# A graph layer's two sums stay in SBUF for its gated update, which runs tile by tile

## Chip, cores, metric

The kernel is one program on one core of one Trainium2 chip. The metric is the device time of one execution in microseconds (us). The median of three runs before the change is 10552.48 us (10541.03 to 10554.78).

Five engines run side by side and meet at semaphores: TensorE (PE in the profile, with its weight loads as PEld), VectorE (DVE), ScalarE (ACT), GpSimd (POOL) and SyncE (SP), which here only issues DMAs. Matmul results land in PSUM, eight banks of 512 float32 columns in each of 128 partitions, and are read from there by VectorE and ScalarE.

## Reference, cut to what matters

Four layers follow each other on 6250 nodes of 256 features and 200000 edges. The change is in the first, a gated graph layer:

```python
def _L0_gnn_ref(feat, src, dst, iw, ow, ...):
    h = (feat - mean) * jax.lax.rsqrt(var + EPS) * gamma + beta
    feat_in = h @ W_in + b_in
    feat_out = h @ W_out + b_out
    a_in = jax.ops.segment_sum(feat_in[src] * iw[:, None], dst, num_segments=N)
    a_out = jax.ops.segment_sum(feat_out[dst] * ow[:, None], src, num_segments=N)
    a = jnp.concatenate((a_in, a_out), axis=1)
    i_i, i_n = jnp.split(a @ W_x2i + b_x2i, 2, axis=1)
    h_i, h_n = jnp.split(h @ W_h2h, 2, axis=1)
    input_gate = jax.nn.sigmoid(i_i + h_i)
    new_gate = jnp.tanh(i_n + h_n)
    return new_gate + input_gate * (h - new_gate)
...
x = x + _L0_gnn_ref(_layernorm(x, axis=-1), src, dst, ...)
x = x + _L0_ffn_ref(_layernorm(x, axis=-1)[None], ...)[0]
```

So per node: two sums of 256 features each (`a_in`, `a_out`), a product of the 768 values (sums and `h`) with a 768 x 512 weight, two gates, a mix with `h`, a residual add to `x`, and the row norm that the next layer reads.

## The kernel before, in words

The program is a row of stages that run one after the other. Each stage allocates its tiles and semaphores, writes out a program for each engine, and ends with a barrier of all engines; what passes from stage to stage lies in DRAM. Nodes are kept as `TILES` = 49 tiles of `P` = 128 rows, and many stages work in `BLOCKS` = 7 blocks of `BT` = 7 tiles.

Three stages matter here.

- `expand_stage` is untouched, but it holds a loop of the form that the change brings: for each of 49 tiles TensorE transposes the next tile (L1112), multiplies the present one (L1123) and adds a bias row by a matmul of one partition (L1124), with two PSUM banks for each.
- `pair_stage` forms the two sums in SBUF, `acc_in` and `acc_out`, 128 x 49 x 256 float32 each. VectorE adds every product from PSUM into them (L1306). At its end SP writes both to DRAM, `a_in` (L1261) and `a_out` (L1263), and waits until they have landed; then comes the barrier.
- `update_stage` reads them back a block at a time. SP first loads the weights `w` and bias `b` (L1387 to L1389) and block 0 of `a_in`, `a_out`, `h` and `x` (through `load_block`, L1359). For each block TensorE transposes 42 squares of 128 x 128 into PSUM (L1421), four to a bank; ScalarE copies the banks to `aT` (L1442); TensorE then runs seven tiles of six 512-column products each (L1428), and VectorE adds the bias from PSUM (L1458). When all seven are done ScalarE applies Sigmoid and Tanh to the whole block (L1446, L1447), VectorE does five wide steps over 1792 columns (L1465 to L1469) and the row norm (`RowNorm.on_vector`, L120 to L132, with a Sqrt on ScalarE, L138), and SP stores `x1` and `y1` (L1398, L1399).

`a_in`, `a_out`, `h`, `x`, `aT`, `gate` and `y` have one buffer each in `update_stage`. SP therefore loads the next block's sums once the present block is transposed, its `h` only after the first wide step has read the present one (`step`), and its `x` only after the stores have landed (`written`). The order on each engine is that of the text: within a block transposes, products, gates, mix, norm.

A float32 product appears as two TensorE passes in the trace, so the 294 products of L1428 are 588 rows; a transpose is one.

After the update, `moe_stage` begins with SP's load of its weights (L1509).

Of the kernel before, what the change touches and what calls it, by code (L numbers as in the profile page):

```python
# [100 lines left out]
class RowNorm:  # L101
# [14 lines left out]
    def on_vector(self, dve, i, tile):  # L116

        nc = self.nc
        for j in range(BT):
            ins = nc.vector.bn_stats(self.stats[:, j, :], tile(j))  # L120
        ins.then_inc(self.stats_done, 1)
        dve.wait_ge(self.stats_done, i + 1)
        hold(dve)
        for j in range(BT):
            ins = nc.vector.bn_aggr(self.mv[:, j, :], self.stats[:, j, :])
        ins.then_inc(self.mv_done, 1)
        dve.wait_ge(self.sd_done, i + 1)
        nc.vector.reciprocal(self.rstd[:, :, :], self.sd[:, :, :]).then_inc(self.rstd_done, 1)
        dve.wait_ge(self.rstd_done, i + 1)
        hold(dve)  # L130
        for j in range(BT):
            ins = nc.vector.tensor_scalar(tile(j), tile(j), self.mv[:, j, 0:1], self.rstd[:, j, :],  # L132
                                          ALU.subtract, ALU.mult)
        ins.then_inc(self.done, 1)
# [1078 lines left out]
def pair_stage(nc, K, kept, feat_in, sent_rows, a_in, a_out):  # L1213
# [5 lines left out]
    with stage(nc, "pair") as s:  # L1219
        acc_in, acc_out = s.sb("acc_in", [P, TILES, DIM]), s.sb("acc_out", [P, TILES, DIM])  # L1220
# [5 lines left out]
        kept_loaded, cleared, indexed, picked, summed_in, summed_out, added_in, added_out, written = (  # L1226
            s.sem(n) for n in ("kept_loaded", "cleared", "indexed", "picked", "summed_in", "summed_out", "added_in",
                               "added_out", "written"))
# [17 lines left out]
        def _(sp):  # L1246
# [120 lines left out]
def update_stage(nc, K, x, h, a_in, a_out, w_x2i, b_x2i, w_h2h, x1_out, y1_out):  # L1367

    with stage(nc, "upd") as s:
# [9 lines left out]
        w_loaded, loaded, x_loaded, transposed, aT_ready, product, biased, gates, step, written = (  # L1379
            s.sem(n) for n in ("w_loaded", "loaded", "x_loaded", "transposed", "aT_ready", "product", "biased", "gates",  # L1380
                               "step", "written"))
        block = s.block()
        n_banks = -(-KT * BT // 4)

        @block.sync
        def _(sp):
            sp.dma_start(w[:, 0:4, :], w_x2i.rearrange("(k p) n -> p k n", p=P)).then_inc(w_loaded, 16)  # L1387
            sp.dma_start(w[:, 4:6, :], w_h2h.rearrange("(k p) n -> p k n", p=P)).then_inc(w_loaded, 16)
            sp.dma_start(b[:, :], row_bc(b_x2i)).then_inc(w_loaded, 16)  # L1389

            def turn(i, last=False):
                if not last:
                    sp.wait_ge(transposed, (i + 1) * n_banks)
                    load_block(sp, (a_in, a_out), srcs[0:2], i + 1, loaded)
                    sp.wait_ge(step, i * 5 + 1)
                    load_block(sp, (h,), srcs[2:3], i + 1, loaded)
                sp.wait_ge(norm.done, i + 1)
                sp.dma_start(tiles_of(x1_out)[:, bass.ds(i * BT, BT), :], xb[:, :, :]).then_inc(written, 16)  # L1398
                sp.dma_start(tiles_of(y1_out)[:, bass.ds(i * BT, BT), :], y[:, :, :]).then_inc(written, 16)  # L1399
                if not last:  # L1400
                    sp.wait_ge(written, 32 * i + 32)
                    load_block(sp, (x,), (xb,), i + 1, x_loaded)

            load_block(sp, (a_in, a_out, h), srcs, 0, loaded)
            load_block(sp, (x,), (xb,), 0, x_loaded)
            with sp.Fori(0, BLOCKS - 1) as i:
                turn(i)
            turn(BLOCKS - 1, last=True)
            sp.wait_ge(written, 32 * BLOCKS)

        @block.tensor
        def _(pe):
            pe.wait_ge(w_loaded, 48)
            with pe.Fori(0, BLOCKS) as i:
                pe.wait_ge(loaded, 48 * i + 48)
                for n in range(n_banks):

                    pe.wait_ge(aT_ready, i * n_banks + n + 1)
                    for m in range(4 * n, min(4 * n + 4, KT * BT)):
                        j, k = divmod(m, KT)  # L1420
                        ins = nc.tensor.transpose(K.ps[n % 4][:, (m % 4) * P:(m % 4 + 1) * P],  # L1421
                                                  srcs[k // 2][:, j, (k % 2) * P:(k % 2 + 1) * P], K.ident[:, :])
                    ins.then_inc(transposed, 1)
                pe.wait_ge(aT_ready, (i + 1) * n_banks + 4)
                for j in range(BT):
                    pe.wait_ge(biased, i * BT + j + 1)
                    for k in range(KT):
                        ins = nc.tensor.matmul(K.ps[4 + j % 2][:, :], aT[:, KT * j + k, :], w[:, k, :],  # L1428
                                               start=(k == 0), stop=(k == KT - 1))
                    ins.then_inc(product, 1)  # L1430

        @block.scalar
        def _(act):
            act.sem_inc(aT_ready, 4)
            with act.Fori(0, BLOCKS) as i:

                act.wait_ge(biased, i * BT + 2)
                hold(act)
                for n in range(n_banks):
                    act.wait_ge(transposed, i * n_banks + n + 1)  # L1440
                    width = min(4, KT * BT - 4 * n)
                    nc.scalar.activation(aT[:, 4 * n:4 * n + width, :],  # L1442
                                         K.ps[n % 4][:, 0:width * P].rearrange("p (m q) -> p m q", q=P),
                                         ACT.Copy).then_inc(aT_ready, 1)
                act.wait_ge(biased, (i + 1) * BT + 2)
                nc.scalar.activation(gate[:, :, 0:DIM], gate[:, :, 0:DIM], ACT.Sigmoid).then_inc(gates, 1)  # L1446
                nc.scalar.activation(gate[:, :, DIM:], gate[:, :, DIM:], ACT.Tanh).then_inc(gates, 1)  # L1447
                norm.on_scalar(act, i)

        @block.vector  # L1450
        def _(dve):
            dve.wait_ge(w_loaded, 48)
            dve.sem_inc(biased, 2)  # L1453

            def turn(i, first=False):
                for j in range(BT):
                    dve.wait_ge(product, i * BT + j + 1)
# [993 lines left out]
```

## Time and profile before

| | before |
|---|---|
| median of three runs | 10552.48 us |
| lowest and highest run | 10541.03 and 10554.78 us |
| the profiled execution: time | 10573.15 us |
| the profiled execution: span | 10571.2 us |
| mean granted TensorE clock | 0.895 |
| PE busy | 7495.2 us (71%) |
| DVE busy | 5890.2 us (56%) |
| POOL busy | 5133.7 us (49%) |
| ACT busy | 3270.9 us (31%) |
| HBM read and written | 1058.00 and 604.22 MB |

The profiled execution has a time of its own, 1.95 us more than its span; durations below come from it alone. Busy shares are means over stages that are bound by different things, so a change in one stage has to be read from that stage's stretch of the span. Here that stretch runs from the last addition of the pair stage (5610.81 us) to the first DMA of the next layer (6101.53 us). In a timeline row stand the start, the duration, the engine, the line and operation, its tiles, and in square brackets the idle time of the engine before it with what ended it. Rows that follow each other without a gap are merged, with their count.

### The profile page before, as it was taken

What the parts mean: (1) busy time and instruction counts of PE and PEld (TensorE: products, weight loads), DVE (VectorE), ACT (ScalarE), POOL (GpSimd) and SP (SyncE); (2) the same over time, 40 slices, a digit from 0 to 9 for tenths busy, and PEclk for the clock granted to TensorE, in tenths of its full rate; (3) what the DMA queues carried; (4) which work ended last, traced back from release to release, by engine and by line L of the source; (5) the groups of instructions that cost most, each with busy time, mean ns of one, the idle gap of its engine ahead of it and who ended that gap; (6) DMA issues with size and microseconds to landing.
All of it is one profiled execution on the core that took longest, in us unless ns stands there. A gap on an engine that the chain in (4) does not pass through costs nothing. (4 is left out here: it accounts for less than half of the span.)

```text
span 10571.2 us, 142702 instructions
## 1 busy us (share of the span) xinstructions
PE 7495.2 (71%) x31009; PEld 5316.2 (50%) x31010; DVE 5890.2 (56%) x13972; ACT 3270.9 (31%) x9514; POOL 5133.7 (49%) x5015
## 2 busy tenths in 40 slices
PE   2718888888885777777775789976777677763294
PEld 1205555555553656556553356645555555553163
DVE  5864444444443666666662333338888888875313
ACT  2305555555553000000001222215555555541120
POOL 0006666666665777777770000007777777760000
PEclk9759999999997999999997889989999999996597
DMA  6205555555554666666665210135665655673202
GB/s 209 98 35 184 176 184 180 181 178 181 181 179 155 210 203 203 207 204 204 204 196 146 76 48 30 36 115 186 189 192 187 190 187 187 190 170 104 85 28 87
DMA packets 765194, 1634.73 MB, mean 155 GB/s; under 512 B 227248, under 2 KB 422948, under 8 KB 712476
## 3 DMA queue, kind: packets, MB, share of 16 engines
q0 software_dynamic: 241680, 687.07, 21.8%
q1 hardware_dynamic: 457277, 682.48, 19.3%
q10 hardware_dynamic: 66164, 264.33, 6.6%
q8 instruction: 30, 0.49, 0.0%
q14 instruction: 43, 0.35, 0.0%
HBM read 1058.00 MB, written 604.22 MB: 157 GB/s over the span
## 5 line engine op out<-in xcount | busy, mean ns | idle before, releaser
L1762 POOL DMA_INDIRECT msg_got<-up,msg_index x1664 | 1836.3, 1104 | 2036.5 <-DVE msg_index L1774 1536.0
L883 POOL DMA_INDIRECT sent_rows<-exp_second_half x1664 | 1627.3, 978 | 1693.9 <-ACT exp_second_half L1048 1253.4
L1273 POOL DMA_INDIRECT pair_got<-feat_in,pair_index x1664 | 1657.9, 996 | 552.4 <-issue 462.4
L1860 PE MATMUL psum<-msg_first,msg_same 128*128 128x256 f32 x3328 | 1101.3, 414 | 731.5 <-DVE msg_second L1799 706.5
L1841 ACT ACTIVATE msg_xsh<-msg_got,msg_row 128x64 f32<-128x64 f32 x4992 | 1236.9, 334 | 1164.8 <-DMA msg_got<-up,msg_index 1112.6
L1349 PE MATMUL psum<-pair_got,pair_pick_in 128*128 128x256 f32 x3328 | 894.8, 416 | 554.3 <-DMA pair_got<-feat_in,pair_index 553.6
L1860 PEld LDWEIGHTS psum<-msg_first,msg_same 128*128 128x128 f32 x3328 | 640.2, 202 | 977.8 <-DVE msg_acc L1806 827.4
L1860 PE MATMUL psum<-msg_second,msg_same 128*128 128x256 f32 x3328 | 1051.7, 399 | 0.0
L1349 PEld LDWEIGHTS psum<-pair_got,pair_pick_in 128*128 128x128 f32 x3328 | 652.8, 204 | 767.5 <-DMA pair_got<-feat_in,pair_index 680.9
L1146 PE MATMUL psum<-exp_fo,exp_second_half 128*128 x3328 | 932.9, 406 | 37.7 <-issue 24.5
L572 DVE TENSOR_TENSOR prep_first_half<-psum,exp_second_half 125x512 f32<-125x512 f32 x800 | 553.3, 692 | 712.6 <-PE psum L496 707.3
L1340 PE MATMUL psum<-pair_sent,pair_pick_out 128*128 128x256 f32 x3328 | 813.9, 389 | 74.3 <-DVE pair_pick_out L1298 74.3
L1048 ACT ACTIVATE exp_second_half<-psum,exp_second_half 128x256 f32<-128x256 f32 x1664 | 697.6, 471 | 430.4 <-PE psum L1146 429.8
L496 PE MATMUL psum<-exp_second_half,prep_first_half 64*125 64x256 f32 x3200 | 577.5, 438 | 278.2 <-DVE prep_first_half L572 277.6
L1146 PEld LDWEIGHTS psum<-exp_fo,exp_second_half 128*128 128x128 f32 x3328 | 613.4, 201 | 266.0 <-issue 213.5
L1340 PEld LDWEIGHTS psum<-pair_sent,pair_pick_out 128*128 128x128 f32 x3328 | 655.0, 197 | 177.0 <-DVE pair_pick_out L1298 68.6
L1860 PEld LDWEIGHTS psum<-msg_second,msg_same 128*128 128x128 f32 x3328 | 675.1, 203 | 105.1
L1442 ACT ACT_TABLE_LOAD x7 | 9.0, 1283 | 2296.5 <-DVEq L1453 2295.7
L1306 DVE TENSOR_TENSOR pair_acc_out<-pair_acc_out,psum 128x256 f32 x832 | 347.3, 417 | 443.1 <-issue 427.9
L496 PEld LDWEIGHTS psum<-exp_second_half,prep_first_half 64*125 64x125 f32 x3200 | 243.5, 187 | 606.6 <-DVE prep_first_half L572 325.0
L1294 DVE TENSOR_SCALAR pair_pick_in<-count,pair_local_all,pair_ids 128x128 f32<-128x128 f32 x1664 | 470.9, 362 | 98.9 <-PE psum L1340 57.6
L953 DVE TENSOR_TENSOR exp_second_half<-exp_second_half,base 128x4 f32 (+1 forms) x416 | 67.3, 162 | 787.6 <-DMA exp_second_half<-records 512.1
(383 smaller groups left out, 11393.7 us busy)
## 6 DMA issues: line engine op xcount, KB each, us to landing
pair_sent<-sent_rows SPq DMA_DIRECT2D x208, 1056.0 KB, 5.4
msg_row<-edge_w SPq DMA_DIRECT2D x832, 264.0 KB, 3.0
edge_w<-prep_first_half ACTq DMA_DIRECT2D x200, 1031.2 KB
sent_rows<-exp_zero SPq DMA_DIRECT2D x101, 264.0 KB, 4.8
sent_rows<-exp_second_half POOLq DMA_INDIRECT x1664
pair_got<-feat_in,pair_index POOLq DMA_INDIRECT x1664
msg_got<-up,msg_index POOLq DMA_INDIRECT x1664, 3.2
rows_dst<-in_edge_rows POOLq DMA_DIRECT2D x4, 4687.5 KB, 38.9
```

What stands on the lines that cost most here:

```text
L496: ins = self.nc.tensor.matmul(self.weight_part[0:EP, n, :], self.hid3[k % 2][C * n:C * n + C, p * EP:(p + 1) * EP], self.m4[C * n:C * n + ...
L572: self.nc.vector.tensor_tensor(self.out[k % self.OUT][:, 2 * p:2 * p + 2, 0:DIM].rearrange("p n (a d) -> p n a d", d=C), self.weight_part[ ...
L883: nc.gpsimd.indirect_dma_start(out=sent_rows[:, :], out_offset=bass.IndirectOffsetOnAxis(ap=place_i[:, h % RECS, c:c + 1], axis=0), in_=ou ...
L1048: nc.scalar.activation(out_row[:, h % RING, c, 0:DIM], K.ps[2 + p][:, m * DIM:(m + 1) * DIM], ACT.Copy, scale=rec[:, h % RECS, c, R_OW:R_O ...
L1146: ins = nc.tensor.matmul(K.ps[2 + p][:, m * DIM:(m + 1) * DIM], whichT[:, h % 2, c * P:(c + 1) * P], fo[:, where[p], :], start=True, stop= ...
L1273: nc.gpsimd.indirect_dma_start(out=got[:, QUAD * h + c, :], out_offset=None, in_=feat_in[:, :], in_offset=bass.IndirectOffsetOnAxis(ap=ind ...
L1294: TS(pick_in[:, h % 2, c, :], K.count[:, 0:P], local_all[:, slot], ids[:, slot, 1], ALU.is_equal, ALU.mult)
L1340: ins = nc.tensor.matmul(K.ps[4 + (2 * h + p) % 4][:, 0:DIM], pick_out[:, h % 2, c, :], sent[:, h // 2, h % 2 * QUAD + c, 0:DIM], start=(m ...
L1349: ins = nc.tensor.matmul(K.ps[(2 * h + p) % 4][:, 0:DIM], pick_in[:, h % 2, c, :], got[:, QUAD * h + c, :], start=(m == 0), stop=(m == 1))
L1762: nc.gpsimd.indirect_dma_start(out=got[:, QUAD * h + c, :], out_offset=None, in_=table[:, :], in_offset=bass.IndirectOffsetOnAxis(ap=index ...
L1841: ins = nc.scalar.activation(xsh[:, h % 2, c, a, :], got[:, QUAD * h + c, C * (a + 1):C * (a + 2)], ACT.Copy, scale=row[:, h, c, DIM + SH1 ...
L1860: ins = nc.tensor.matmul(K.ps[(2 * h + p) % 8][:, 0:DIM], same[:, h % 2, c, :], terms.rearrange("p k d -> p (k d)"), start=(n == 0 and k = ...
```

## The change

The two sums are allocated in a stage of their own, `sums`, around `pair_stage` and `update_stage`. `pair_stage` no longer writes them out. `update_stage` transposes straight out of them, and later writes the mixed value and the norm into `acc_in` and the new `x` into `acc_out`, from where they are stored. `h` and `x` get two block buffers each; `aT`, `gate`, the PSUM of the transposes (two banks for each of two tiles) and that of the products get two tile buffers each. All engines' programs are written out over 49 tiles: each starts the next tile before it finishes the present one.

```diff
-def pair_stage(nc, K, kept, feat_in, sent_rows, a_in, a_out):
+def pair_stage(nc, K, kept, feat_in, sent_rows, acc_in, acc_out):
...
-        acc_in, acc_out = s.sb("acc_in", [P, TILES, DIM]), s.sb("acc_out", [P, TILES, DIM])
...
             laps(sp, turn)
-            sp.wait_ge(added_in, CHUNKS // 2)
-            sp.dma_start(tiles_of(a_in), acc_in[:, :, :]).then_inc(written, 16)
-            sp.wait_ge(added_out, CHUNKS // 2)
-            sp.dma_start(tiles_of(a_out), acc_out[:, :, :]).then_inc(written, 16)
-            sp.wait_ge(written, 32)
...
-def update_stage(nc, K, x, h, a_in, a_out, w_x2i, b_x2i, w_h2h, x1_out, y1_out):
+def update_stage(nc, K, x, h, acc_in, acc_out, w_x2i, b_x2i, w_h2h, x1_out, y1_out):
...
-        srcs = [s.sb(n, [P, BT, DIM]) for n in ("a_in", "a_out", "h")]
-        xb = s.sb("x", [P, BT, DIM])
-        aT = s.sb("aT", [P, KT * BT, P])
-        gate = s.sb("gate", [P, BT, 2 * DIM])
-        y = s.sb("y", [P, BT, DIM])
+        hb, xb = s.sb("h", [P, 2, BT, DIM]), s.sb("x", [P, 2, BT, DIM])
+        aT = s.sb("aT", [P, 2, KT, P])
+        gate = s.sb("gate", [P, 2, 2 * DIM])
...
         def _(sp):
+            load(0)
             sp.dma_start(b[:, :], row_bc(b_x2i)).then_inc(w_loaded, 16)
+            load(1)
+            for i in range(BLOCKS):
+                here = slice(i * BT, (i + 1) * BT)
+                if i + 2 < BLOCKS:
+                    sp.wait_ge(step, (i + 1) * BT * LINKS)
+                    load(i + 2)
                 sp.wait_ge(norm.done, i + 1)
+                sp.dma_start(tiles_of(x1_out)[:, here, :], acc_out[:, here, :]).then_inc(written, 16)
+                sp.dma_start(tiles_of(y1_out)[:, here, :], acc_in[:, here, :]).then_inc(written, 16)
...
         def _(pe):
+            def turn(t):
+                if t % BT == 0:
+                    pe.wait_ge(h_loaded[t // BT % 2], 16 * (t // BT // 2 + 1))
+                if t >= 2:
+                    pe.wait_ge(aT_ready, t - 1)
+                for k in range(KT):
+                    tile = (acc_in[:, t, :], acc_out[:, t, :], hb[:, t // BT % 2, t % BT, :])[k // 2]
+                    ins = nc.tensor.transpose(K.ps[2 * (t % 2) + k // 4][:, (k % 4) * P:(k % 4 + 1) * P],
+                                              tile[:, (k % 2) * P:(k % 2 + 1) * P], K.ident[:, :])
+                ins.then_inc(transposed, 1)
+
+            turn(0)
             pe.wait_ge(w_loaded, 48)
+            for t in range(TILES):
+                if t + 1 < TILES:
+                    turn(t + 1)
+                pe.wait_ge(aT_ready, t + 1)
+                if t >= 2:
+                    pe.wait_ge(biased, t - 1)
+                for k in range(KT):
+                    ins = nc.tensor.matmul(K.ps[4 + t % 2][:, :], aT[:, t % 2, k, :], w[:, k, :],
+                                           start=(k == 0), stop=(k == KT - 1))
+                ins.then_inc(product, 1)
...
         def _(act):
+            act.dma_start(w[:, 0:4, :], w_x2i.rearrange("(k p) n -> p k n", p=P)).then_inc(w_loaded, 16)
+            act.dma_start(w[:, 4:6, :], w_h2h.rearrange("(k p) n -> p k n", p=P)).then_inc(w_loaded, 16)
+
+            def evict(t):
+                act.wait_ge(transposed, t + 1)
+                if t >= 2:
+                    act.wait_ge(product, t - 1)
+                turned = K.psum[:, 2 * (t % 2):2 * (t % 2) + 2, :].rearrange("p b n -> p (b n)")[:, 0:KT * P]
+                nc.scalar.activation(aT[:, t % 2, :, :].rearrange("p k q -> p (k q)"), turned, ACT.Copy).then_inc(aT_ready, 1)
+
+            evict(0)
+            for t in range(TILES):
+                if t + 1 < TILES:
+                    evict(t + 1)
+                act.wait_ge(biased, t + 1)
+                nc.scalar.activation(gate[:, t % 2, 0:DIM], gate[:, t % 2, 0:DIM], ACT.Sigmoid).then_inc(gates, 1)
+                nc.scalar.activation(gate[:, t % 2, DIM:], gate[:, t % 2, DIM:], ACT.Tanh).then_inc(gates, 1)
+                if t % BT == 0 and t:
+                    norm.on_scalar(act, t // BT - 1)
+            norm.on_scalar(act, BLOCKS - 1)
...
         def _(dve):
+            def bias(t):
+                dve.wait_ge(product, t + 1)
+                if t >= 2:
+                    dve.wait_ge(step, (t - 1) * LINKS)
+                TT(gate[:, t % 2, :], K.ps[4 + t % 2][:, :], b[:, :], ALU.add).then_inc(biased, 1)
+
+            def mix(t):
+                i, j = divmod(t, BT)
+                link = Chain(dve, step, t * LINKS)
...
+                y, x1 = acc_in[:, t, :], acc_out[:, t, :]
+                link(TT(y, hb[:, i % 2, j, :], new, ALU.subtract))
+                link(TT(y, y, keep, ALU.mult))
+                link(TT(y, y, new, ALU.add))
+                link(TT(x1, xb[:, i % 2, j, :], y, ALU.add))
+                norm.take_stats(j, x1)
+                if j == BT - 1:
+                    norm.take_moments(dve, i)
+
+            def apply(i):
+                norm.apply_to(dve, i, lambda j: acc_out[:, i * BT + j, :], lambda j: acc_in[:, i * BT + j, :])
+
+            for t in range(TILES):
+                bias(t)
+                if t % BT == 1 and t > BT:
+                    apply(t // BT - 1)
+                if t:
+                    mix(t - 1)
+            mix(TILES - 1)
+            apply(BLOCKS - 1)
...
+        with stage(nc, "sums") as s:
+            acc_in, acc_out = s.sb("acc_in", [P, TILES, DIM]), s.sb("acc_out", [P, TILES, DIM])
+            pair_stage(nc, K, kept, feat_in, sent_rows, acc_in, acc_out)
+            update_stage(nc, K, x0, h, acc_in, acc_out, A["L0_gnn_W_x2i"], A["L0_gnn_b_x2i"], A["L0_gnn_W_h2h"], x1, y1)
```

`RowNorm.on_vector` is cut into `take_stats`, `take_moments` and `apply_to`, which the other stages still call in the old order. The copy of `x1` into `y` (L1469) falls away: the norm reads `acc_out` and writes `acc_in`.

How the instructions stand on TensorE in `update_stage`, before: the end of a block's transposes (`upd_a_in`, `upd_a_out`, `upd_h` against the identity) and the first of its products (`upd_aT` by the weights `upd_w`).

```order
L1421 MATMUL psum<-ident,upd_a_in 128x128 x2
L1421 MATMUL psum<-ident,upd_a_out 128x128 x2
L1418 REGISTER_ALU
L1421 MATMUL psum<-ident,upd_h 128x128 x2
L1424 ISA
L1426 ISA
L1428 MATMUL psum<-upd_w,upd_aT 128x512 x6
L1426 REGISTER_ALU
L1428 MATMUL psum<-upd_w,upd_aT 128x512 x6
```

The same place with the change, from TensorE's first instructions of the stage on (`sums_acc_in` and `sums_acc_out` are the two sums):

```order
L1417 MATMUL psum<-ident,sums_acc_in 128x128 x2
L1417 MATMUL psum<-ident,sums_acc_out 128x128 x2
L1417 MATMUL psum<-ident,upd_h 128x128 x2
L1417 MATMUL psum<-ident,sums_acc_in 128x128 x2
L1417 MATMUL psum<-ident,sums_acc_out 128x128 x2
L1417 MATMUL psum<-ident,upd_h 128x128 x2
L1430 MATMUL psum<-upd_w,upd_aT 128x512 x6
L1417 MATMUL psum<-ident,sums_acc_in 128x128 x2
L1417 MATMUL psum<-ident,sums_acc_out 128x128 x2
L1417 MATMUL psum<-ident,upd_h 128x128 x2
L1430 MATMUL psum<-upd_w,upd_aT 128x512 x6
```

Before, 42 transposes stood ahead of 42 products; now the six transposes of the next tile stand between the six products of one tile and those of the next.

On ScalarE with the change, around the end of the first block (tile 7's gates; L1444 is the copy to `aT`, L148 the Sqrt of the norm):

```order
L1444 ACTIVATE upd_aT<-psum 128x768
L1451 ACTIVATE upd_gate<-upd_gate 128x256
L1452 ACTIVATE upd_gate<-upd_gate 128x256
L148 ACT_TABLE_LOAD
L148 ACTIVATE upd_ln_sd<-upd_ln_mv,eps 128x7
L1444 ACTIVATE upd_aT<-psum 128x768
L1451 ACT_TABLE_LOAD
L1451 ACTIVATE upd_gate<-upd_gate 128x256
```

Copy, Sigmoid and Tanh follow each other without a table load, where before there was one ahead of the copies and one ahead of the gates in every block; the Sqrt keeps its own, and the gates after it get one.

## Rows read from the trace of the kernel before

**Rows 1.** Windows view: stretch, length, busy us (count) per engine, PEclk, DMA share, GB/s.

```profile
5610.80:5646.40 35.60, 0.00 (x0) 0.00 (x0) 0.01 (x1) 0.00 (x0) 0.00 (x0) 0.54 1.01 361
5646.40:5671.20 24.80, 7.56 (x43) 7.34 (x43) 0.00 (x0) 7.36 (x13) 0.00 (x0) 0.56 0.67 223
5671.20:6074.70 403.50, 306.74 (x840) 159.89 (x840) 121.46 (x210) 80.08 (x103) 0.00 (x0) 0.86 0.24 82
6074.70:6101.50 26.80, 0.00 (x0) 0.00 (x0) 15.40 (x28) 4.87 (x4) 0.00 (x0) 0.56 0.19 68
```

**Rows 2.** Timeline, from the last addition of the pair stage to the first product.

```profile
5610.39 0.42 DVE L1306 TENSOR_TENSOR pair_acc_in<-pair_acc_in,psum 128x256 f32 x1 [0.95 <-PE psum L1349]
...
5646.45 0.38 SPq L1387 DMA_DIRECT2D upd_w<-in_L_gnn_W_x2i  x1
...
5662.66 0.68 PE L1421 MATMUL psum<-ident,upd_a_in 128*128 128x128 f32 x2 [52.42 <-DMA upd_h<-h]
...
5668.50 0.38 PE L1421 MATMUL psum<-ident,upd_h 128*128 128x128 f32 x2
5668.72 0.38 PE L1421 MATMUL psum<-ident,upd_a_in 128*128 128x128 f32 x2
...
5671.17 36.31 PE L1428 MATMUL psum<-upd_w,upd_aT 128*128 128x512 f32 x84 [0.98 <-ACT upd_aT L1442]
```

**Rows 3.** DMA issues of the update stage: count, size of each, median us to landing.

```profile
upd_h<-h SPq DMA_DIRECT2D x7, 896.0 KB, 4.9
...
y<-upd_y SPq DMA_DIRECT2D x7, 896.0 KB, 5.8
```

**Rows 4.** Timeline of the first block: two bias additions, then the next block's beginnings.

```profile
5676.62 0.69 DVE L1458 TENSOR_TENSOR upd_gate<-psum,upd_b 128x512 f32<-128x512 f32 x1 [65.82 <-PE psum L1428]
...
5681.77 0.69 DVE L1458 TENSOR_TENSOR upd_gate<-psum,upd_b 128x512 f32<-128x512 f32 x1 [4.46 <-PE psum L1428]
...
5718.82 0.68 PE L1421 MATMUL psum<-ident,upd_a_in 128*128 128x128 f32 x2 [11.33 <-DMA upd_h<-h]
...
5732.06 36.31 PE L1428 MATMUL psum<-upd_w,upd_aT 128*128 128x512 f32 x84 [0.93 <-ACT upd_aT L1442]
```

**Rows 5.** Timeline of the last block's end, up to the next layer's first DMA.

```profile
6074.72 0.69 DVE L1458 TENSOR_TENSOR upd_gate<-psum,upd_b 128x512 f32<-128x512 f32 x1 [4.46 <-PE psum L1428]
6075.45 1.70 ACT L1446 ACTIVATE upd_gate<-upd_gate 128x1792 f32<-128x1792 f32 x1 [35.91 <-DVE upd_gate L1458]
...
6090.62 0.58 DVE L125 BATCH_NORM_AGGREGATE upd_ln_mv<-upd_ln_stats 128x2 f32<-128x6 f32 x7
...
6094.25 0.38 SPq L1398 DMA_DIRECT2D x<-upd_x  x1
6094.68 0.56 SPq L1399 DMA_DIRECT2D y<-upd_y  x1
6101.53 0.39 SPq L1509 DMA_DIRECT2D moe_w<-in_L_ffn_w  x1
```

**Rows 6.** Timeline of TensorE in the expand stage's tile loop: one period and a bit.

```profile
440.93 0.44 PE L1112 MATMUL psum<-ident,prep_first_half 128*128 128x128 f32 x2
441.20 1.88 PE L1123 MATMUL psum<-exp_pr_w,exp_pr_hT 128*128 128x512 f32 x4
443.01 1.12 PE L1124 MATMUL psum<-exp_pr_b,ones 1*128 1x512 f32 x2
444.06 0.44 PE L1112 MATMUL psum<-ident,prep_first_half 128*128 128x128 f32 x2
```

**Rows 7.** Windows view of 100 us of that loop.

```profile
400.00:500.00 100.00, 100.00 (x249) 36.24 (x249) 98.44 (x46) 29.05 (x93) 0.00 (x0) 0.98 0.12 41
```

**Rows 8.** Timeline of that loop's start: one weight load, with the wait ahead of it.

```profile
364.03 0.34 PEld L1123 LDWEIGHTS psum<-exp_pr_w,exp_pr_hT 128*128 128x128 f32 x1 [0.52 <-issue]
```

**Rows 9.** Groups by line, engine and shape: busy us, mean ns, idle before with releaser.

```profile
L1442 ACT ACTIVATE upd_aT<-psum 128x512 f32<-128x512 f32 x70 | 38.4, 602 | 13.2 <-PE psum L1421 12.4
...
L1446 ACT ACT_TABLE_LOAD x7 | 9.0, 1283 | 0.1
```

More of the change, by code:

```diff
@@ L124, in on_vector, with apply_to @@
         for j in range(BT):
-            ins = nc.vector.bn_aggr(self.mv[:, j, :], self.stats[:, j, :])
+            ins = self.nc.vector.bn_aggr(self.mv[:, j, :], self.stats[:, j, :])
         ins.then_inc(self.mv_done, 1)
+    def apply_to(self, dve, i, tile, into):
+        nc = self.nc
         dve.wait_ge(self.sd_done, i + 1)
@@ L131, in on_vector @@
         for j in range(BT):
-            ins = nc.vector.tensor_scalar(tile(j), tile(j), self.mv[:, j, 0:1], self.rstd[:, j, :],
+            ins = nc.vector.tensor_scalar(into(j), tile(j), self.mv[:, j, 0:1], self.rstd[:, j, :],
                                           ALU.subtract, ALU.mult)
@@ L1382, in update_stage @@
+        h_loaded, x_loaded = s.sems("h_loaded", 2), s.sems("x_loaded", 2)
         block = s.block()
-        n_banks = -(-KT * BT // 4)
+        LINKS = 4
         @block.sync
         def _(sp):
-            sp.dma_start(w[:, 0:4, :], w_x2i.rearrange("(k p) n -> p k n", p=P)).then_inc(w_loaded, 16)
-            sp.dma_start(w[:, 4:6, :], w_h2h.rearrange("(k p) n -> p k n", p=P)).then_inc(w_loaded, 16)
-            sp.dma_start(b[:, :], row_bc(b_x2i)).then_inc(w_loaded, 16)
[L1391 to L1396, printed above, removed]
-                sp.wait_ge(norm.done, i + 1)
[L1398 to L1408, printed above, removed]
@@ L1432, in _ @@
         @block.scalar
         def _(act):
[L1434 to L1448, printed above, removed]
+            act.dma_start(w[:, 0:4, :], w_x2i.rearrange("(k p) n -> p k n", p=P)).then_inc(w_loaded, 16)
@@ L1450, in _ @@
         @block.vector
         def _(dve):
+            TT = nc.vector.tensor_tensor
             dve.wait_ge(w_loaded, 48)
[L1453 to L1457, printed above, removed]
-                    nc.vector.tensor_tensor(gate[:, j, :], K.ps[4 + j % 2][:, :], b[:, :], ALU.add).then_inc(biased, 1)
-                link = Chain(dve, step, i * 5)
-                if not first:
-                    dve.wait_ge(written, 32 * i)
-                dve.wait_ge(loaded, 48 * i + 48)
-                dve.wait_ge(x_loaded, 16 * i + 16)
-                dve.wait_ge(gates, 2 * i + 2)
-                link(nc.vector.tensor_tensor(y[:, :, :], srcs[2][:, :, :], gate[:, :, DIM:], ALU.subtract))
-                link(nc.vector.tensor_tensor(y[:, :, :], y[:, :, :], gate[:, :, 0:DIM], ALU.mult))
-                link(nc.vector.tensor_tensor(y[:, :, :], y[:, :, :], gate[:, :, DIM:], ALU.add))
-                link(nc.vector.tensor_tensor(xb[:, :, :], xb[:, :, :], y[:, :, :], ALU.add))
-                link(nc.vector.tensor_copy(y[:, :, :], xb[:, :, :]))
-                norm.on_vector(dve, i, lambda j: y[:, j, :])
```

52 lines of the change are left out of this document (22 added, 30 removed).

## The prediction

> **What bounds the kernel now.** The change touches only the stretch from the last addition of the pair stage, which ends at 5610.39 + 0.42 = 5610.81 us [rows 2], to the next layer's first DMA at 6101.53 us [rows 5]: 490.7 us of a span of 10571.2. I read the windows of that stretch first, to see which engine works in which part; then the timeline inside each part, for what each engine waits on; last the prices of single operations and the one loop of this kernel that already has the form that the change brings.
>
> The windows cut the stretch in three [rows 1]. The entry, 5610.8 to 5671.2: for 35.6 us no engine computes while 361 GB/s leave for DRAM, which is the writing of the sums; then 24.8 us of loads and the first block's transposes. The body, 403.5 us: TensorE is busy 306.7 us, VectorE 121.5, ScalarE 80.1, and the DMA engines for 0.24 of the time. No engine is full; they take turns. The tail, 26.8 us, has no TensorE row at all.
>
> The timeline shows the turns. A block's 42 products are 84 passes in 36.31 us, 0.432 each [rows 2]; a bias addition follows every 5.15 us, which is 12 passes exactly, so a tile boundary that only waits on a semaphore costs nothing there [rows 4]. From one block's first product to the next one's lie 5732.06 - 5671.17 = 60.89 us [rows 2, 4], so 24.6 us of each block pass without a product: gates, wide steps, the load of `h` (TensorE idles 11.33 us for it) and transposes [rows 4]. Waiting costs clock too: the windows' PEclk is 0.54 to 0.56 in the idle stretches and 0.86 in the body [rows 1].
>
> **The change, part by part.** The sum is made against the profiled execution (10573.15 us, of which 10571.2 are span). That is 20.7 us, or 0.2%, above the median of 10552.48; I take the saving off the median. Differences below 0.2%, some 21 us, count as no change: about what a measurement of this kernel can tell.
>
> *Entry.* Before, 5671.17 - 5610.81 = 60.4 us up to the first product. Now nothing is written, so only the barrier stands between the stages. Its price is bounded by the update's own end: `y` is issued at 6094.68 and lands some 5.8 us later [rows 3, 5], the next stage's first DMA goes at 6101.53, so 1.05 us; I take 1.5, bounds 1 to 3. Then the first product needs `w`, `b` and block 0 of `h`; `x` stands ahead of `b` in SP's queue, and the second block's loads stand behind it. Before, from the first load to the first transpose were 5662.66 - 5646.45 = 16.2 us [rows 2], for 1792 KB of weights and bias and three blocks of 896 KB. Now two blocks have to be there: 896 KB fewer, 2.5 us at the 361 GB/s of [rows 1], leaves 13.7. `w` goes out on ScalarE's queue, two issues ahead of its first copy, which has nothing to copy yet. After `w` TensorE does tile 1's transposes before the first product: three pairs at the cold pace (14 pairs from 5662.66 to 5668.50, 0.42 each [rows 2]), with a change of kind 1.4 us. Sum 1.5 + 13.7 + 1.4 = 16.6; saved **43.8**, give or take 4.
>
> *Body.* Before 403.5 us from the first product to the last bias addition. Now TensorE runs without a block's pause, and I price it as the bound:
> - products: 49 x 5.15 = 252.4, and 0.3 from the last pass to the addition (5676.62 - 5671.17 less 5.15) [rows 2, 4];
> - transposes: two passes every 0.22 us at full clock (5668.50, 5668.72) [rows 2], so 0.66 a tile; tile 0's and tile 1's lie ahead, about 48 x 0.66 = 31.7;
> - changes of kind, 48 times transposes to products and back. The trace of `update_stage` has none that isn't covered by a wait. The nearest rows are the expand loop's: 441.20 - 440.93 is two transposes and 0.05; 443.01 - 441.20 is four passes and 0.09; 444.06 - 443.01 is two passes and 0.19 [rows 6]. Transposes to products is the 0.05; products to another kind lies at 0.09 to 0.19. I take 0.20 a tile, 9.6; bounds 0 (nothing excludes that the boundary hides) and all three, 0.33, 16;
> - the clock: TensorE starts cold. Before, its first 5.84 us went at half pace, 0.42 a pair against 0.22 [rows 2]; if it is as long now, 4.4 us of it fall on products and lose 2.2, bounds 0 and 4.
>
> That is 296.2; saved **107.3**.
>
> The Trainium skill (TensorE: Matmul & The Clock Gate, Step-by-step: what each phase is for) says that TensorE pulls weight loads ahead of matmuls in flight. By it the changes of kind would cost nothing and the time would be 9.6 us lower; the expand loop's rows disagree, with 0.33 a tile.
>
> The cover of this part is that the other engines stay under 6.0 us a tile. VectorE: bias 0.69 [rows 4], five operations of 256 columns at no more than the 0.42 of the same width from PSUM [rows 2], a seventh of the norm (6094.25 - 6090.62 = 3.63) [rows 5]: 3.3 us. That the wide steps become narrow is paid there, off the path. ScalarE: the copy of 768 columns at most 1.5 x 0.602 [rows 9], two gates of 256 columns at less than 0.60 each: 2.1 us. Table loads, 1.28 each [rows 9], fall from three to two a block, and one of them stands ahead of the gates after the Sqrt, not ahead of the copy. The wait that the change adds is the Sqrt's on ScalarE once a block: it needs the moments, which VectorE makes after the next tile's bias, a mix and the aggregate, some 3.7 us after the product ended; behind it stands the copy of tile t+2, done near 4.9 us, whose product is due at 0.66 + 0.2 + 5.15 + 0.66 = 6.7 us. So 1.8 us of slack. If that goes, six block boundaries pay it, not 49 tiles. On SP the stores of a block stand behind the load of the block after next, which waits on `step` of the same block; nobody waits for the stores before the end.
>
> *Loads.* `h` of a block is issued when the block before the last is mixed, some seven tiles or 42 us early, and lands in 4.9 [rows 3]: the 11.33 us go. What would be late next is only the copy on ScalarE.
>
> *Tail.* Before 26.8 us. Now the last bias addition with hand-off 0.73 (6075.45 - 6074.72) [rows 5]; tile 47's mix stands between it and tile 48's, each five operations at up to 0.44, so 4.4; the gates hide under the first. Aggregate to `x` store 3.63 and store to the next DMA 7.28 as before [rows 5]. Sum 16.0; saved **10.8**, bounds 9 and 12.
>
> Sum 43.8 + 107.3 + 10.8 = 161.9 us. 10573.15 - 161.9 = 10411 for the profiled execution, 10552.5 - 161.9 = **10391** for the median (1.5% less). The pair stage's instructions and everything from `moe_stage` on are the same.
>
> **The rivals.**
>
> *A wait takes the pause's place (chance 0.13).* If ScalarE's copy comes late at every tile, products wait for it: hand-off 0.26, copy 0.90, hand-off 0.3, some 1.4 us a tile, 67 us over 48 tiles: 10458. For: before, the step from the last transpose to the first product did cost TensorE 0.93 to 0.98 us [rows 2, 4]. Against: each tile's transposes now precede a whole tile of products, 5.15 us. It decides once ScalarE runs 4 us late at each tile, and its work is 2.1. In between lie cases of 10 to 60 us.
>
> *The clock falls, and the kernel gets slower (0.03).* If TensorE stayed at its half level (1.2 GHz) throughout, a product pass would take 0.34 + 0.52 = 0.86 [rows 8] and everything in the body twice its time: 252 + 32 = 284 us more, 10391 + 284 = 10675. The gain is gone when 162 / 284, that is 57%, of the tiles run so. For: the stage idles TensorE before it starts, and transposes come between. Against: transposes alone took it from 0.42 a pair to 0.22 before [rows 2], and the expand loop, which alternates the same way over its PSUM banks, had a granted clock of 0.98 over 100 us [rows 7].
>
> The Trainium skill (same page, A second HAM failure mode: psum-queue depth-cycling) tells of a kernel that cycled PSUM banks each iteration and whose clock went back and forth for short idles between groups of matmuls. By that rule this rival would hold; the trace of the expand loop speaks against it.
>
> *The change does not do what it says (0.04).* The first load could be bound by both blocks rather than one (the second's 1792 KB share the DMA engines with `w`), and `h` could come late at each block as before: 5 us and up to 6 x 11.3. That gives 10396 to 10464. Against: `h` is 42 us early.
>
> **How the numbers follow.** My forecast holds with 0.80: 10391, its own range from 10363 (no changes of kind, the lower bounds of entry, tail and clock, 17 together, 11 for the lowest run) to 10413 (the upper bounds of the same, 14, six block boundaries at 1 us, 2 for the highest run). The first rival takes 0.13 from there to 10458, the third 0.04, the clock 0.03. The range that should hold the time 8 times in 10 goes from 10360 up into the first rival's middle cases, 10445. Faster by more than 0.2% are the forecast, the first and the third rival: 0.96; same 0.01, slower 0.03.
>
> **What would show it.** Right: no DMA row of 6272 KB; first product about 16.6 us after the last pair addition; bias additions 6.0 us apart (5.15 + 0.66 + 0.20) across block ends too; PEclk near 1 in the body; TensorE waiting on nothing but its own work; last addition to `moe_w` in 16 us. Wrong: additions 7 us or more apart with TensorE waiting on `upd_aT` (first rival); passes at 0.86 (second); idle before `upd_h` transposes (third); or a later stage that is longer by what this one saves.

## The result, and the profile after

| | before | after |
|---|---|---|
| median | 10553.63 us (4 runs) | 10379.12 us (4 runs) |
| lowest and highest run | 10541.03 and 10562.79 | 10369.51 and 10384.77 |
| the profiled execution: time, span | 10573.15, 10571.2 | 10369.51, 10367.9 |
| mean granted TensorE clock | 0.895 | 0.904 |
| HBM read and written | 1058.00 and 604.22 MB | 1045.15 and 591.37 MB |

The ratio is 0.9827, with a 95% interval from 0.9814 to 0.9841: 174.5 us, or 1.7%, were saved, where 162 were predicted. The time lies inside the range, 12 us below the forecast. The bytes that fell, 12.85 MB each way, are the two sums (2 x 49 x 128 x 256 x 4 bytes), written and read once.

The same three parts as in [rows 1], in the windows view of the kernel after: the entry from the last pair addition, the body from 0.9 us into the first products to the last bias addition, the tail to the next layer's first DMA (stretch, length, busy us and count of PE, PEld, DVE, ACT, POOL, then PEclk, DMA share, GB/s):

```profile
5595.40:5613.20 17.80, 3.82 (x14) 2.91 (x15) 0.03 (x1) 1.51 (x2) 0.00 (x0) 0.57 0.82 282
5613.20:5897.00 283.80, 283.75 (x870) 140.16 (x868) 147.00 (x374) 86.05 (x163) 0.00 (x0) 1.00 0.21 73
5897.00:5913.40 16.40, 0.00 (x0) 0.00 (x0) 7.88 (x26) 2.31 (x4) 0.00 (x0) 0.64 0.32 112
```

TensorE is busy 283.75 of the body's 283.80 us, where it was busy 306.7 of 403.5 before [rows 1], and its granted clock there rose from 0.86 to 1.00, its level of 2.4 GHz. So the 118.8 us that the body lost are some 97 of idle time and 22 of busy time, though its TensorE rows are 30 more than before. VectorE's work grew from 121.5 to 147.0 us (narrow steps) and lies beside it. The whole stretch takes 318.0 us against 490.7, 172.7 less. The two profiled spans differ by 203 us; the other 30, some 15 each, lie ahead of the last pair addition and behind the next layer's first DMA, where the instructions are the same and profiles of one and the same kernel differ by 2 to 15 us in either part.

The entry, in the timeline of the kernel after (start, duration, engine, line and operation, idle before with its releaser):

```profile
5595.01 0.42 DVE L1310 TENSOR_TENSOR sums_acc_in<-sums_acc_in,psum 128x256 f32 x1
5597.86 0.39 SPq L1392 DMA_DIRECT2D upd_h<-h  x1
...
5606.27 0.69 PE L1417 MATMUL psum<-ident,sums_acc_in 128*128 128x128 f32 x2 [11.41 <-DMA upd_h<-h]
...
5610.92 0.69 PE L1417 MATMUL psum<-ident,sums_acc_in 128*128 128x128 f32 x2 [3.11 <-DMA upd_b<-in_L_gnn_b_x2i]
...
5612.26 6.59 PE L1430 MATMUL psum<-upd_w,upd_aT 128*128 128x512 f32 x12
...
5618.96 0.69 DVE L1466 TENSOR_TENSOR upd_gate<-psum,upd_b 128x512 f32<-128x512 f32 x1 [23.54 <-PE psum L1430]
```

The DMA of 6272 KB of each sum is gone. From the end of the last addition, 5595.43, to the first DMA are 2.43 us; from there to tile 1's transposes, which stand behind the wait for `w` and `b`, 13.06; to the first product 1.34 more: 16.83 in all, where 60.4 stood before [rows 2].

TensorE in the body, one tile of its timeline:

```profile
5653.53 0.38 PE L1417 MATMUL psum<-ident,sums_acc_in 128*128 128x128 f32 x2
5653.75 0.38 PE L1417 MATMUL psum<-ident,sums_acc_out 128*128 128x128 f32 x2
5653.97 0.38 PE L1417 MATMUL psum<-ident,upd_h 128*128 128x128 f32 x2
5654.19 5.32 PE L1430 MATMUL psum<-upd_w,upd_aT 128*128 128x512 f32 x12
5659.34 0.38 PE L1417 MATMUL psum<-ident,sums_acc_in 128*128 128x128 f32 x2
```

No row has an idle time in brackets. Six transposes take 5654.19 - 5653.53 = 0.66 us, twelve passes 5659.34 - 5654.19 = 5.15, and nothing lies between them: a tile takes 5.81 us. All that TensorE waited for in the whole stretch is in the waits view (engine and line, releaser: us in total, times, longest):

```profile
PE psum L1417 <- DMA upd_h<-h: 11.4, 1, 11.4
PE psum L1417 <- DMA upd_b<-in_L_gnn_b_x2i: 3.1, 1, 3.1
```

Both are of the entry; the 0.98 us at the copy and the 11.33 at a block's `h` [rows 2, 4] are gone. The tail answers to [rows 5], in the timeline of the kernel after:

```profile
5896.99 0.69 DVE L1466 TENSOR_TENSOR upd_gate<-psum,upd_b 128x512 f32<-128x512 f32 x1 [2.29 <-PE psum L1430]
...
5902.12 0.58 DVE L132 BATCH_NORM_AGGREGATE upd_ln_mv<-upd_ln_stats 128x2 f32<-128x6 f32 x7
...
5905.76 0.37 SPq L1404 DMA_DIRECT2D x<-sums_acc_out  x1
...
5913.36 0.38 SPq L1530 DMA_DIRECT2D moe_w<-in_L_ffn_w  x1
```

Last addition to next DMA: 16.37 us, before 26.8.

### The profile page after: what moved, and what is told of

It is laid out like the page before. It is cut to its first block and busy times, and to the rows that moved or that the text cites. A ratio compares the mean times of both kernels' runs of the same rounds, so it can differ in the third digit from the quotient of the medians.

```text
span 10367.9 us, 142596 instructions
## 1 busy us (share of the span) xinstructions
PE 7447.9 (72%) x31009; PEld 5280.9 (51%) x31010; DVE 5901.5 (57%) x14133; ACT 3268.8 (32%) x9563; POOL 5111.6 (49%) x5015
## 3 DMA queue, kind: packets, MB, share of 16 engines
HBM read 1045.15 MB, written 591.37 MB: 158 GB/s over the span
## 5 line engine op out<-in xcount | busy, mean ns | idle before, releaser
L1783 POOL DMA_INDIRECT msg_got<-up,msg_index x1664 | 1814.4, 1090 | 1865.0 <-DVE msg_index L1795 1370.6
L1444 ACT ACTIVATE upd_aT<-psum 128x768 f32<-128x768 f32 x49 | 38.8, 792 | 2262.9 <-PE psum L1417 2262.9
L1310 DVE TENSOR_TENSOR sums_acc_out<-sums_acc_out,psum 128x256 f32 x832 | 346.8, 417 | 443.0 <-issue 426.7
L1298 DVE TENSOR_SCALAR pair_pick_in<-count,pair_local_all,pair_ids 128x128 f32<-128x128 f32 x1664 | 471.4, 359 | 97.8 <-PE psum L1344 54.3
```

The costliest lines, as they stand in the source:

```text
L1298: TS(pick_in[:, h % 2, c, :], K.count[:, 0:P], local_all[:, slot], ids[:, slot, 1], ALU.is_equal, ALU.mult)
L1783: nc.gpsimd.indirect_dma_start(out=got[:, QUAD * h + c, :], out_offset=None, in_=table[:, :], in_offset=bass.IndirectOffsetOnAxis(ap=index ...
```

## The experiments

The theory says: the entry falls because the sums need no round trip, and the body because TensorE's work of neighbouring tiles now follows without a pause, so that its 12 passes and 6 transposes set the pace. The rival for the body is that the sums' place in SBUF, with fewer bytes to load, does it. The prediction missed the body by 11.5 us (284.7 us instead of 296.2), and a second pair of theories concerns that. In the first, the 0.33 us a tile seen in the expand loop [rows 6] belong to any change between transposes and products; in the second, to the bias product of one partition that stands there (a product whose weights have one row only).

### Tile by tile, with the round trip back

```diff
# pair_stage, SP, at its end
+            sp.wait_ge(added_in, CHUNKS // 2)
+            sp.dma_start(tiles_of(a_in), acc_in[:, :, :]).then_inc(spilled, 16)
...
# update_stage, load(i)
+                sp.dma_start(acc_in[:, here, :], tiles_of(a_in)[:, here, :]).then_inc(h_loaded[i % 2], 16)
+                sp.dma_start(acc_out[:, here, :], tiles_of(a_out)[:, here, :]).then_inc(h_loaded[i % 2], 16)
```

> The change with the sums' way through DRAM put back: the pair stage writes both out and waits, the update loads them block by block, two blocks ahead, into the same places. Everything else is tile by tile as in the change. My theory (the write and the longer first load make up the entry; the body's gain comes from the order of the work alone): entry, from the last pair addition to the first product, 16.8 us in the change, becomes 35.6 + 2 + 18 + 1.4 = 57; bias additions stay 5.79 us apart, body 285 us, tail 16.4; about 40 us more than the change, 10420. Rival (the body gains because the sums are no longer read back beside it): additions 6.5 us or more apart, body 320 or more, TensorE waiting for loads, total more than 75 us above the change.

Measured: 10422.54 us median (4 runs), 0.9866 of before (0.985 to 0.9883). Its windows:

```profile
5594.30:5648.60 54.30, 2.92 (x13) 2.52 (x14) 0.01 (x1) 0.81 (x1) 0.00 (x0) 0.54 1.00 356
5648.60:5932.90 284.30, 284.24 (x871) 140.41 (x870) 147.03 (x374) 86.71 (x163) 0.00 (x0) 1.00 0.33 113
```

The entry is 37.5 us longer than with the change (54.3 us, where 57 were expected) and the body as long, though its DMA share is 0.33 instead of 0.21. The whole time is 43 us above the change's 10379.12, where about 40 were expected. The body's gain does not come from the bytes that are no longer moved.

### The sums in SBUF, with the block order of before

```diff
# update_stage of before
-                        ins = nc.tensor.transpose(K.ps[n % 4][:, (m % 4) * P:(m % 4 + 1) * P],
-                                                  srcs[k // 2][:, j, (k % 2) * P:(k % 2 + 1) * P], K.ident[:, :])
+                        tile = (acc_in[:, i * BT + j, :], acc_out[:, i * BT + j, :], hb[:, j, :])[k // 2]
+                        ins = nc.tensor.transpose(K.ps[n % 4][:, (m % 4) * P:(m % 4 + 1) * P],
+                                                  tile[:, (k % 2) * P:(k % 2 + 1) * P], K.ident[:, :])
...
```

> The kernel before with only the sums kept in SBUF: its transposes read them there, h and x still have one buffer each, and the work goes block by block as before. My theory: entry 2.4 + 11 + 8.5 = 22 us; a block still takes 60 us, since its h and not its sums ended TensorE's wait, so the body stays at 403 (give or take 5) and the tail at 26.8; about 38 us less than before, 10515. Rival (residency gives most): body at 340 or less, total below 10460.

Measured: 10536.22 us (6 runs), 0.9979 of before (0.9962 to 0.9995), which is 5 to 40 us less; the 38 that were expected lie near its end, and the parts tell more than the whole. Its windows, and what TensorE waited for `h`:

```profile
5589.80:5611.60 21.80, 7.73 (x42) 7.53 (x42) 0.01 (x1) 7.24 (x13) 0.00 (x0) 0.61 0.52 169
5611.60:6015.30 403.70, 307.51 (x840) 160.62 (x840) 121.42 (x210) 80.33 (x103) 0.00 (x0) 0.85 0.17 55
6015.30:6042.40 27.10, 0.00 (x0) 0.00 (x0) 15.40 (x28) 4.87 (x4) 0.00 (x0) 0.56 0.19 68
```
```profile
PE psum L1415 <- DMA upd_h<-h: 82.1, 7, 13.7
```

The entry loses 38.6 us of 60.4, the body and the tail nothing (403.7 and 27.1 against 403.5 and 26.8). So the two halves of the change add up: some 38 us are the round trip with either order, and the rest, 119 us of the body, 10 of the tail and 5 of the entry, is the order of the work with its double buffers. Those two were not taken apart. Of the waits for `h`, 13.7 us are the entry's and the other six, 68.4 us, the body's; so a second buffer of `h` alone, with the block order, might have brought a good part of the 119, and no run shows how much.

### One buffer for `aT`

```diff
-        aT = s.sb("aT", [P, 2, KT, P])
+        aT = s.sb("aT", [P, KT, P])
...
-                if t >= 2:
-                    act.wait_ge(product, t - 1)
+                if t >= 1:
+                    act.wait_ge(product, t)
```

> The change with one buffer for aT in place of two, so that ScalarE's copy of the next tile waits for this tile's products: the first rival's late copy, made on purpose. My theory: the copy is hidden by the second buffer alone; taken away, each tile pays hand-off 0.25, copy 0.80, hand-off 0.25, less the 0.65 of transposes that run beside it, so additions 6.4 us apart and a body of 316. By the prediction's price of that rival, 1.4 a tile, additions 7.2 apart and a body of 352. Rival (the second buffer does nothing): 5.79 apart.

Measured: 10404.63 us (1 run); the bias additions are (5925.7 - 5619.6) / 48 = 6.38 us apart. TensorE's timeline shows the wait that this makes:

```profile
5697.03 5.42 PE L1430 MATMUL psum<-upd_w,upd_aT 128*128 128x512 f32 x12 [0.30 <-ACT upd_aT L1444]
5702.29 0.38 PE L1417 MATMUL psum<-ident,sums_acc_in 128*128 128x128 f32 x2
...
5703.41 5.42 PE L1430 MATMUL psum<-upd_w,upd_aT 128*128 128x512 f32 x12 [0.30 <-ACT upd_aT L1444]
```

A copy that is late at every tile costs 6.38 - 5.81 = 0.57 us, not the 1.4 of the prediction's first rival: six transposes, 0.66 us, run beside the copy and hide that much of it. Of the 0.57, 0.47 lies between the transposes and the first product (5703.41 less 5702.72 + 0.22), and 0.10 inside the products (5702.29 - 5697.03 = 5.26). With this buffer doubled the wait does not exist, so the rival fell. The windows view of this body also bears on the clock:

```profile
5620.00:5925.70 305.70, 290.35 (x854) 138.48 (x852) 146.62 (x373) 87.07 (x163) 0.00 (x0) 1.00 0.20 67
```

TensorE idles 0.3 us ahead of nearly every tile's products, and the granted clock stays at 1.00.

### The bias by a product of one partition

```diff
# update_stage, TensorE
...
+                nc.tensor.matmul(K.ps[4 + t % 2][:, :], K.ones[0:1, :], b[0:1, :], start=False, stop=True).then_inc(product, 1)
...
# expand_stage, TensorE
...
-                nc.tensor.matmul(K.ps[6 + t % 2][:, :], K.ones[0:1, :], b[:, :], start=False, stop=True).then_inc(product, 1)
```

In the update VectorE then copies where it added. The expand loop leaves its bias out.

> Tells what the expand loop's 0.33 us a tile belongs to, which the prediction took over as 0.20 for changes between transposes and products, and of which the change shows nothing. In the update the bias now comes by a product of one partition, as in the expand loop, and VectorE only copies; in the expand loop the bias product is left out (feat_in and feat_out lack their bias, so the sums differ). Theory A (the gaps stand around the product of one partition): additions 5.79 + 0.86 + 0.33 = 6.98 us apart in the update, and the expand loop's period falls from 3.14 to 4 x 0.43 + 0.22 = 1.94. Theory B (the gaps stand at any change of kind where products are short): additions 5.79 + 0.86 = 6.65 apart, and the expand loop's period 2.2 or more.

Measured: 10445.35 us (1 run); in the update (5963.5 - 5627.7) / 48 = 7.00 us a tile. TensorE there:

```profile
5698.37 5.32 PE L1430 MATMUL psum<-upd_w,upd_aT 128*128 128x512 f32 x12
5703.62 1.12 PE L1431 MATMUL psum<-upd_b,ones 1*128 1x512 f32 x2
5704.67 0.44 PE L1417 MATMUL psum<-ident,sums_acc_in 128*128 128x128 f32 x2
...
5705.38 5.32 PE L1430 MATMUL psum<-upd_w,upd_aT 128*128 128x512 f32 x12
```

and in the expand loop, without it:

```profile
442.16 0.38 PE L1122 MATMUL psum<-ident,prep_first_half 128*128 128x128 f32 x2
442.38 1.88 PE L1133 MATMUL psum<-exp_pr_w,exp_pr_hT 128*128 128x512 f32 x4
444.10 0.38 PE L1122 MATMUL psum<-ident,prep_first_half 128*128 128x128 f32 x2
```

This decides for theory A. Put into the update, the product of one partition brings its two passes (0.86) and the gaps of the expand loop with it: 5703.62 - 5698.37 = 5.25 is twelve passes and 0.10; 5704.67 - 5703.62 = 1.05 is two passes and 0.19; 5705.38 - 5704.67 = 0.71 is six transposes and 0.05, which lies in the first pair. Taken out of the expand loop, it takes the gaps along: a period is 1.94 us, two transposes (0.22) and four passes (1.72) with nothing between. The weight loads say where the gaps come from. First the two beside the product of one partition, in the timeline of this run; then one between full products and transposes, in that of the change:

```profile
5703.61 0.29 PEld L1431 LDWEIGHTS psum<-upd_b,ones 1*128 1x128 f32 x2 [0.76 <-issue]
5704.66 0.20 PEld L1417 LDWEIGHTS psum<-ident,sums_acc_in 128*128 128x128 f32 x2 [0.76 <-issue]
```
```profile
5618.26 0.14 PEld L1417 LDWEIGHTS psum<-ident,sums_acc_in 128*128 128x128 f32 x1 [0.24 <-issue]
```

The last begins 0.43 us ahead of its transpose (5618.69), beside the pass before it. The first two begin with their own passes (5703.62 and 5704.67), so nothing hides them. Why they are not taken ahead stays open.

The whole time is some 61 us above the change's, and the update's body 59.0 (343.7 against 284.7). The expand loop's last pass starts 49 us earlier (474.4 against 523.3 us) and shows in no shorter time. It is one run, but it fits that this loop is not what its stage ends with.

### Half of the products

```diff
-                for k in range(KT):
+                for k in range(3):
...
```

> The change with three of the six products of every tile left out (the sums' second half and h take no part in the gates), to see whether TensorE's passes alone set the pace. My theory: additions fall from 5.79 to what is next, TensorE's 5.79 - 6 x 0.43 = 3.22 or VectorE's work of 3.0 to 3.4 a tile: 3.2 to 3.6 apart, body 155 to 176. Rival (a chain through ScalarE and VectorE, copy to product to bias to gates, holds the pace and TensorE only fills it): 4 or more apart, body above 195.

Measured: 10258.69 us (1 run); (5788.5 - 5627.6) / 48 = 3.35 us a tile. In 150 us of its body, and among TensorE's waits there:

```profile
5630.00:5780.00 150.00, 145.34 (x537) 78.11 (x536) 135.57 (x354) 79.70 (x150) 0.00 (x0) 1.00 0.39 133
```
```profile
PE psum L1430 <- ACT upd_aT L1444: 4.7, 6, 0.8
```

TensorE still sets the pace, with VectorE now close (135.6 of 150). The six waits of 0.8 us stand at the block ends. ScalarE's timeline shows one of them:

```profile
5651.64 1.28 ACT L148 ACT_TABLE_LOAD   x1
5653.76 0.30 ACT L148 ACTIVATE upd_ln_sd<-upd_ln_mv,eps 128x7 f32<-128x7 f32 x1 [0.83 <-DVE upd_ln_mv L132]
5653.96 0.79 ACT L1444 ACTIVATE upd_aT<-psum 128x768 f32<-128x768 f32 x1
```

The Sqrt waits for VectorE's moments, the copy stands behind it, and TensorE's next product starts at 5654.81, after 0.78 us of idle time. The prediction gave the copy 1.8 us of slack at a block's end; less 2.58 us of products (six passes), that is a wait of 0.8. With all products it stays hidden; the timeline of the change shows the same place:

```profile
5663.32 0.79 ACT L1444 ACTIVATE upd_aT<-psum 128x768 f32<-128x768 f32 x1
...
5665.80 5.32 PE L1430 MATMUL psum<-upd_w,upd_aT 128*128 128x512 f32 x12
```

The copy ends at 5664.11, 1.7 us ahead of its product.

### The first loads ahead of the barrier

`w`, `b` and the first block of `h` go into tiles of the stage around, and ScalarE issues their loads at the start of the pair stage.

```diff
# pair_stage
+        @block.scalar
+        def _(act):
+            act.wait_ge(kept_loaded, 32)
+            ahead_of(act)
...
```

> The change as it is, beside the next run on the same chip. Entry 16.8 us, additions 5.79 apart, body 285, tail 16.4, 174 us less than before.

> The change, with what its first product waits for (weights, bias and block 0 of h, 2.7 MB) loaded on ScalarE's queue at the start of the pair stage, while VectorE clears the sums there. My theory (the change's entry is load time behind a barrier of 2.4 us): entry 2.4 + transposes 0.7 + hand-off 0.25 + copy 0.8 + hand-off 0.3, about 4.5 to 5.5 us in place of 16.8; pair stage as long as before; 11 to 12 us less than the change. Rival (the 2.7 MB delay the pair stage's own loads, at 386 GB/s by up to 7 us): 4 to 5 us less. Other rival (TensorE then starts at the half level and loses what the loads gave): entry 5, but the first 12 to 24 passes at 0.86, 2 to 5 us of it given back.

Measured, five runs each: 10382.54 us for the change (0.9827 of before, 0.9813 to 0.9842), 10384.69 with the loads ahead (0.9831, 0.9816 to 0.9846). In the stretch the edit does what was expected; its timeline:

```profile
5600.25 0.42 DVE L1315 TENSOR_TENSOR sums_acc_in<-sums_acc_in,psum 128x256 f32 x1
...
5603.14 0.66 PE L1420 MATMUL psum<-ident,sums_acc_in 128*128 128x128 f32 x2 [3.04 <-PEq L87]
...
5605.73 5.59 PE L1433 MATMUL psum<-sums_w,upd_aT 128*128 128x512 f32 x12
...
5905.86 0.38 SPq L1530 DMA_DIRECT2D moe_w<-in_L_ffn_w  x1
```

The first product comes 5.1 us after the last addition instead of 16.6, the stretch takes 5905.86 - 5600.67 = 305.2 us against 317.9. The first twelve passes took 5.42 us, where full clock gives 5.15, so the rival of the half level gives back 0.3 us and not 2 to 5. The whole time did not fall, where 11 to 12 us were expected. Twelve microseconds are 0.12% of the time, below what five runs tell apart, so both ran again:

> The kernel with the loads ahead once more, five rounds, since its stretch was 12.6 us shorter (305.3 us against 317.9) and its whole time was not. If nothing else pays for it, the stretch is again 304 to 306 us and over both sets of runs the median lies 8 to 16 us below that of the change alone. The rival: the loads' early place, or what lies behind the update, gives the 12 us back; then the stretch is as short, the medians agree within 4 us over both sets, and the part behind the next layer's first DMA is longer by some 12 us in every profile.

> The change alone once more, beside the run with the loads ahead: stretch 317 to 319 us, median 10370 to 10390 us.

Measured: 10375.43 us with the loads ahead and 10387.97 without. The stretches are 5889.32 - 5585.28 = 304.0 and 5924.25 - 5607.08 = 317.2 us. Over the ten runs of each the medians are 10377.3 and 10384.3 us; 7 us apart, with 11 and 15 us of scatter from run to run (one standard deviation), which puts the difference somewhere between 18 us faster and 11 slower. Neither the 8 to 16 us of the theory nor the 4 of the rival came out. The stretch is shorter in both profiles; that the whole time follows is not shown. From the next layer's first DMA to the end the profiles have 4477 and 4468 us with the loads ahead, 4465, 4462 and 4455 without, for the same instructions. The rival's 12 us in every profile are not there: 4468 is 3 us above 4465, and the kernel before has 4470 and the one with the block order 4480, both without loads ahead. It can't be excluded that a part of the gain is given back there.

## Why the prediction was right, and where it was off

- **Entry.** 16.8 us instead of 16.6, by errors that cancel: the barrier took 2.43 us instead of 1.5 (the bounds were 1 to 3), the loads 13.06 instead of 13.7, the transposes 1.34 instead of 1.4. A fit to 0.2 us is luck: the barrier is no fixed price. From the last addition to the first DMA the two other profiles of the change have 2.43 and 0.94 us, with entries of 16.6 and 15.2, and the two with the loads ahead 2.43 and 1.51. That the round trip is what was saved is shown by the first two experiments, for some 38 of the 43.6 us.
- **Changes of kind.** This is the term that was mis-sized. The prediction took 0.20 us a tile, 9.6 us, from the expand loop, and its working set the gaps there down to the step from products to "another kind". The measured price is 0. The gaps belong to the product of one partition, which that loop has and the update does not; without it they go, with it they come. The 0.05 that was read as the step from transposes to products lies within the transposes behind that product. The lower bound of 0 was right. The Trainium skill (TensorE: Matmul & The Clock Gate, Step-by-step: what each phase is for) says that weight loads are pulled ahead of matmuls in flight, under one of two conditions. The trace agrees between full products and transposes, where the load starts 0.43 us ahead, and not beside the product of one partition, where it starts with its pass; whether both conditions fail there is not shown.
- **The rest of the body.** The first twelve passes took 5618.69 - 5612.26 = 6.43 us instead of 5.15, a loss of 1.28 to the half clock where 2.2 was taken. That price differs between executions: the two other profiles of the change lost 1.49 and 2.14. The last tile has no transposes of a next one behind it, so that they count 47 times and not 48 (0.66). With the 9.6 these make 11.2 of the 11.5 us.
- **Waits.** That `h` would not be late and that ScalarE's copy, with the Sqrt once a block, stays hidden, is right: its slack at a block's end is 1.7 us where 1.8 were predicted, and the run with half of the products uses it up. The price of the first rival was too high: a copy late at every tile costs 0.57 us, not 1.4. VectorE's 147 us in 283.8 are 3.0 a tile, where at most 3.3 were taken.
- **Clock.** The rival of a half clock has no support: 1.00 over 283.8 us, in a loop that alternates over four PSUM banks for transposes and two for products. With one buffer for `aT` it also had a short idle time at each tile, and the clock was 1.00 over 305.7 us. The Trainium skill's account of a clock that goes back and forth where banks are cycled with short idles between groups of matmuls (same page, A second HAM failure mode: psum-queue depth-cycling) does not come true in either run. A body held at the half clock was not tried.
- **Tail.** 16.4 us instead of 16.0.

Sum by the trace: 43.6 + 118.8 + 10.4 = 172.8 us against 161.9, nearly all of the difference from the body; the medians differ by 174.5.

## What to carry to other kernels

Write out on TensorE the next tile's transposes ahead of this tile's products and give every handed-over tile two buffers (shown here for `aT`, where one buffer cost 0.57 us a tile; the others were not taken away). Then add up TensorE's own passes, and check of the other engines that their work a tile is shorter (here 3.0 and 1.8 us, under 5.81) and that what TensorE needs next does not stand behind a longer chain, as the copy does behind the Sqrt at a block's end. When a price is taken from another loop, look at every operation in that loop that the new one lacks, before a gap is put down to what both have. Keeping the sums in SBUF was worth their round trip and nothing beyond it.

## What the runs showed of the hardware that was not expected

- Between transposes and full float32 products, in both directions, TensorE loses nothing. A product of one partition and 512 columns costs its two passes of 0.43 us and 0.34 more: 0.10 ahead, 0.19 behind, 0.05 in the first transposes after it. Its weight load starts with its own pass, not ahead of it.
- What the half clock costs at the start differs between executions of one kernel. In the three profiles of the change the first twelve passes took 6.43, 6.64 and 7.29 us at granted clocks of 0.80, 0.78 and 0.71, each after idle times of 10 to 12 and some 3 us and twelve transposes. With the loads ahead they took 5.42 and 5.22 us at 0.95 and 0.99, after one idle time of 3.0 and 2.1 us and the same transposes at 0.50. What makes the difference within one kernel stays open.
